# A new table of turns for two interleaved tiles in a perceiver block on one Trainium2 core

## The chip, the cores and the metric

The kernel runs on one core of one Trainium2 chip. A core has five engines that each take their own instructions in order: TensorE (PE in the profile; its weight loads are listed as PEld), VectorE (DVE), ScalarE (ACT), GpSimd (POOL) and SyncE (SP, which starts transfers). They meet through semaphores alone. The metric is the device time of one execution in microseconds (us); lower is better.

## The reference

128 sequences of 32 tokens with 256 features pass through two layers; every step adds its result to x:

```python
x = x + L0_xattn(layernorm(x), ctx)     # one head of 256 over 257 context rows, with q/k/v biases
x = x + L0_attn(layernorm(x))           # 16 heads of 16, causal, then an output projection
x = x + L0_ffn(layernorm(x))            # gate/up/down 256-1024-256, ternary weights, 8-bit activations
x = x + L1_xattn(ctx, layernorm(x))     # 16 heads of 16 over the 257 context rows (keys, values of ctx)
x = x + L1_attn(layernorm(x))           # 16 heads of 64, no mask
x = x + L1_ffn(layernorm(x))            # router, 2 of 8 experts, and a shared gated MLP
```

## The kernel before

**Tiles.** Four sequences make one tile of 128 tokens on the 128 partitions; there are 32 tiles. They run in two lanes, lane 0 and lane 1, each with its own half of the arena in SBUF and its own four banks of PSUM.

**Stages.** The "first" half of the program takes every tile through the first four lines of the reference, the "second" through the self-attention and the router, the "third" through the experts. Only the first half and the piece that joins it to the second are changed. Each tile of the first half has two parts: part 1 (tensor1, scalar1, vector1, gpsimd1) is cross-attention, self-attention and the first two thirds of the FFN; part 2 (tensor2 and so on) is the end of the FFN and the second cross-attention, "lattn", whose eight units of two heads' groups are numbered 0 to 7.

**What sets the order.** While one lane is in part 2 (the older tile, letter o), the other is in part 1 (the younger tile, y). Each part is written as a generator that yields after each step. The table ORDER holds, for each engine, a string of o and y: each letter lets the older or the younger generator go on by one step. So the table alone decides how the instructions of two tiles stand on each engine; the sequence inside one tile is that of the generators. skewed() builds a loop of 15 trips with two such passes in it (lane 0 older, then lane 1 older), and one more pass behind the loop: 31 passes with the strings of "first". joined() is the piece between the halves, with the strings of "between".

**Names of steps** that are used below, with their lines. On PE, of the younger tile: xt_ps1 and xt_ps2 (transposes, L528), q0_ps (L388), s1_ps (scores, L550), pt1_ps (L557), a1_ps (probabilities times context, L565 to L569), y1_ps (value projection, L401), qk_ps and v_ps (L388, L401), self_s (self-attention scores, L587 to L592), self_pt (L599), gate and up2 (L628). Of the older tile: hq_ps (transposes, L742), ffn_y (L748), v4.0 to v4.3 and k4.0 to k4.3 (values and keys of ctx, all at L381), q4 (L762), s4.0 to s4.7 (scores for the maxima, L682), l4 (L692 to L697), st4.0 to st4.7 (turned scores, L711 to L715), o4.0 to o4.7 (values, L732 to L735), y4 (output projection, L781). On ScalarE: a1_f (copy of a1, L788), vlf3 (L843), q4_h (cast, L846), k4h (L850), hqt (L788), self_p (L809), l4exp (L855), p4.0 to p4.7 (exponentials, L832), sel_act (L862), and xt5_hi (L1198) between the halves. On VectorE: x_1 (L923), bn_stats, bn_aggr, ln_var and xn of a layer norm (L886 to L892), k4f0 to k4f3 (copies, L1004), s4max0 to s4max7 (maxima, L1009), qk_f (L930), qe (L934), tops and self_shift (L940, L941), om4.0 to om4.7 with a reciprocal ahead of each (L1014, L1015), r3b0 and r3b1 (L977), amaxh (L978), sel (L1020), hq (L984, five short steps behind amaxh), x_4 (L1024).

The waits that matter here, in the code's words:

```python
need("a1_f")                 # ahead of y1_ps (L573)
need("vl_f", NB)             # ahead of k4.0 (L658)
need("s4_max", u - 1)        # ahead of s4.u, u >= 2 (L679): its bank is read by the maximum of s4.(u-2)
need("s4_max", UNITS)        # ahead of l4 (L688)
need("qe")                   # ahead of self_s (L584)
need("l4_exp")               # ahead of st4.1 (L707)
need("sel")                  # ahead of y4 (L779)
need("hq")                   # ahead of hq_ps (L740)
need("hqt")                  # ahead of ffn_y (L745)
```

Of the kernel before, what the change touches and what calls it, by code (L numbers as in the profile page):

```python
# [99 lines left out]
def each(names, n):  # L100

    return [name for _ in range(n) for name in names.split()]
# [4 lines left out]
        tensor="xt_ps1 q0_ps qbk_ps s1_ps pt1_ps a1_ps y1_ps".split(),  # L107
        scalar="xt1_f q0_hi q0_hi exps1 pt1_f a1_f".split(),
        vector="ln_var1 xn1 q0_lo q0_lo exp_bias1 p1_last x_1".split(),
        gpsimd="ln_rstd1 biased1".split()),  # L110
    "selfattn": dict(
        tensor="xt_ps2 qk_ps v_ps self_s self_pt o2_ps self_y".split(),
        scalar="xt2_f qe_act v2_f self_p pt2_f sel2_act sel2_act".split(),
        vector="ln_var2 xn2 qk_f qe self_shift p2_norm sel2 sel2".split(),
        gpsimd="ln_rstd2 biased2".split()),
    "ffn": dict(
        tensor="xq_ps gate_ps gate_ps up_ps up_ps".split(),
        scalar="xqt tanh tanh".split(),
        vector="ln_var3 xq hq".split(),
        gpsimd=["ln_rstd3"]),  # L120
    "ffn_out": dict(
        tensor="hq_ps ffn_y".split(),
        scalar=["hqt"]),
    "lattn": dict(
        tensor="v4_ps xt_ps4 v4_ps q4_ps v4_ps v4_ps vl_ps k4_ps k4_ps k4_ps k4_ps".split() + ["s4_ps"] * UNITS + "l4_ps st4_ps st4_ps".split()
        + each("o4_ps st4_ps", UNITS - 2) + "o4_ps o4_ps y4_ps".split(),
        scalar="v4_f xt4_f v4_f v4_f v4_f vl_f vl_f vl_f vl_f q4_h k4_h k4_h k4_h k4_h l4_exp".split() + ["p4"] * UNITS + ["sel_act"],
        vector="ln_var4 xn4 qbd4 qbd4 qbd4 qbd4 k4_f k4_f k4_f k4_f".split() + ["s4_max"] * UNITS + ["om4"] * UNITS + "sel x_4".split(),
        gpsimd="ln_rstd4 biased4".split()),
    "attn": dict(  # L130
        tensor="xt_ps5 qk5_ps qk5_ps".split() + each("qk5_ps self5_s", 2) + "self5_s self5_s v5_ps self5_pt".split(),
        scalar="xt5_hi self5_p v5_f pt5_f".split(),
        vector="ln_var5 xn5 xt5_lo".split() + each("qk5_f", GROUPS) + "self5_shift p5_norm".split(),
        gpsimd="ln_rstd5".split()),
    "attn_out": dict(
        tensor="o5_ps self5_y".split(),
        scalar="o5_hi o5_hi".split(),
        vector="o5_lo o5_lo x_5".split(),
        gpsimd=["biased5"]),
    "gate": dict(  # L140
        tensor="xt_ps6 gate6_ps sh_ps rank_ps z_ps".split(),
        scalar="xt6_hi exps6 tanh6 xs_row xs_row h_hi".split(),
        vector="ln_var6 xn6 xt6_lo exp_bias6 top_w chosen sh_f h_lo pair_at base".split(),
        gpsimd=["ln_rstd6"]),
    "rows_in": dict(tensor=["xt_ps7"], scalar=["xt7"], vector=["held7"]),
    "expert_in": dict(
        tensor="u1_ps u3_ps".split(),
        scalar=["tanh7"],
        vector="v7 h7 w7".split()),
    "expert_out": dict(  # L150
        tensor="ht_ps x2_ps".split(),
        scalar=["ht7"],
        vector="x2 pair7 y7".split()),
# [5 lines left out]
for _stage, _engines in STEPS.items():  # L159
    for _engine, _names in _engines.items():  # L160
# [12 lines left out]

ORDER = {
    "first": dict(
        tensor=("oyoyoyyooooyooyoyooooyoyooyooooyoooyoyooyooooooyyooyyooyoo"),
        scalar=("oyyyoooyoyooooooyooyoooyyoyooyoyyoooooyoyyooo"),
        vector=("yyyyoyoooooyyoyyyoyyooooyyoyyyoyoooyooooyooyyyyyooyyooyyyyoyoyyyooyyyyooyyooyyooyooyoyyyyyo"),
        gpsimd=("yoyyoooyoyo"),
        sync=("yyyyyyyyooo"),  # L180
    ),
    "between": dict(
        tensor=("oooyooooooooooooooooooooooyooyyooyyyyooyyooyoooooo"),
        scalar=("oooooooooooooooooyyyooyoyooyoooyyoyyoyoyoyy"),
        vector=("oyyyyyooooooooooooooooooooooyyoyoyooyoyoyyoyoyyyyooooyooooooyy"),
        gpsimd=("yoooooo"),
        sync=("ooo"),
# [2 lines left out]
        tensor=("ooyyyoyoyyyyyoyoyo"),  # L190
        scalar=("ooyooyooooyy"),
        vector=("yyyyooyoyoooooyyoooyooyooooyyoooyyooyoooooooo"),
        gpsimd=("yoooo"),
# [3 lines left out]
        tensor=("yooyo"),  # L197
        scalar=("oyo"),
        vector=("yyyoooo"),
        gpsimd=("oo"),  # L200
# [1740 lines left out]
```

## Time and profile before

| what | value |
|---|---|
| time, median of 3 runs | 3317.95 us (3310.37 to 3321.98) |
| the profiled execution | 3314.95 us, span 3313.1 us |
| PE busy over the span | 2682.2 us (81%) |
| PE weight loads | 2091.4 us (63%) |
| VectorE busy | 1882.8 us (57%) |
| ScalarE busy | 1045.7 us (32%) |
| GpSimd busy | 494.0 us (15%) |
| data moved | 153.57 MB, mean 46 GB/s |

Busy time is the time in which an engine executes; matmuls are pipelined and overlap, so a step's row can start before the row ahead of it has ended. A row of a timeline gives the start in us from the span's start, the length in us, the engine, the line, the operation, what it writes and reads, and the count of instructions merged in it; a bracket at its end gives how long the engine stood idle just before it and for whom. The granted clock of TensorE (PEclk) is a share of full speed: 1.0 is 2.4 GHz, 0.5 is 1.2 GHz.

### The profile page before, as it was taken

What the parts mean: (1) busy time and instruction counts of PE and PEld (TensorE: products, weight loads), DVE (VectorE), ACT (ScalarE), POOL (GpSimd) and SP (SyncE); (2) the same over time, 40 slices, a digit from 0 to 9 for tenths busy, and PEclk for the clock granted to TensorE, in tenths of its full rate; (3) what the DMA queues carried; (4) which work ended last, traced back from release to release, by engine and by line L of the source; (5) the groups of instructions that cost most, each with busy time, mean ns of one, the idle gap of its engine ahead of it and who ended that gap; (6) DMA issues with size and microseconds to landing.
All of it is one profiled execution on the core that took longest, in us unless ns stands there. A gap on an engine that the chain in (4) does not pass through costs nothing.

```text
span 3313.1 us, 114292 instructions
## 1 busy us (share of the span) xinstructions
PE 2682.2 (81%) x45688; PEld 2091.4 (63%) x45783; DVE 1882.8 (57%) x5000; ACT 1045.7 (32%) x2120; POOL 494.0 (15%) x616
## 2 busy tenths in 40 slices
PE   3788888888888888888888888788888888858883
PEld 3566666666666667667667666566766666646662
DVE  4555565555565565565665564555665556635555
ACT  1333333334333333333333333322222222212220
POOL 2111111111111111111111111011111111112221
PEclk9889999989889899899999898889999999979996
DMA  5011111111111111111111111300000000021225
GB/s 179 23 39 48 34 39 48 34 39 45 37 39 45 37 38 45 37 35 48 37 38 44 39 31 59 124 18 16 14 14 14 17 16 14 14 78 63 67 67 181
DMA packets 86140, 153.57 MB, mean 46 GB/s; under 512 B 11224, under 2 KB 39904, under 8 KB 84576
## 3 DMA queue, kind: packets, MB, share of 16 engines
q1 hardware_dynamic: 73136, 117.78, 11.7%
q0 software_dynamic: 6528, 17.87, 1.4%
q10 hardware_dynamic: 6192, 13.38, 1.1%
q8 instruction: 270, 4.42, 0.6%
q14 instruction: 14, 0.11, 0.0%
HBM read 120.37 MB, written 28.62 MB: 45 GB/s over the span
## 4 chain that ended last, share of the span: by engine, by line
issue 54%; PE 25%; DVE 8%; POOL 6%; ACT 3%; DVEq 2%; DMA 2%; SPq 0%; POOLq 0%; ACTq 0%
PE ps L381 15%; POOL mem L463 3%; PE ps L1479 2%; PE ps L1164 2%; POOL x L1036 2%; PE ps L1116 1%; POOL rstd L1030 1%; DVEq L1457 1%; DVE mem L1348 1%; DVE mem L1527 1%; DMA y_tok<-mem 1%; DVE mem L1322 1%; DVE mem L1378 1%; DVE mem L1379 1%; DVE mem L1382 1%
## 5 line engine op out<-in xcount | busy, mean ns | idle before, releaser
L381 PE MATMUL ps<-mem 128*128 128x256 f16 (+1 forms) x4224 | 567.6, 294 | 92.8 <-DVE mem L1348 83.5
L381 PEld LDWEIGHTS ps<-mem 128*128 128x128 f16 x4224 | 438.7, 106 | 183.3 <-DVE mem L1348 87.0
L788 ACT ACTIVATE mem<-ps 128x512 f32<-128x512 f32 (+3 forms) x320 | 177.4, 564 | 427.2 <-PE ps L742 135.7
L381 PE MATMUL ps<-xt,mem 128*128 128x128 f16 x4608 | 280.6, 220 | 29.9 <-DVE xt L1303 29.9
L381 PEld LDWEIGHTS ps<-xt,mem 128*128 128x128 f16 x4608 | 261.5, 98 | 42.9 <-DVE xt L1303 39.9
L1030 POOL TENSOR_TENSOR rstd<-var_eps,neg_half 128x1 f32<-128x1 f32 x128 | 70.1, 548 | 1202.1 <-DVE var_eps L889 1202.1
L463 POOL TENSOR_TENSOR mem<-mem 128x514 f16<-128x514 f32 x136 | 160.9, 1185 | 568.9 <-ACT mem L458 568.9
L1004 DVE COPY mem<-ps 128x514 f32<-128x514 f32 x128 | 88.8, 694 | 261.3 <-PE ps L381 261.3
L1014 DVE RECIPROCAL mem<-ps 128x64 f32<-128x64 f32 x256 | 142.4, 556 | 159.8 <-PE ps L735 158.2
L832 ACT ACTIVATE mem<-ps 128x512 f32<-128x512 f32 x256 | 152.3, 595 | 175.2 <-PE ps L715 175.2
L715 PE MATMUL ps<-mem 64*128 64x128 f32 x2048 | 200.7, 319 | 0.0
L715 PEld LDWEIGHTS ps<-mem 64*128 64x128 f32 x2048 | 148.7, 205 | 62.9 <-issue 62.9
L1479 PE MATMUL ps<-mem 128*128 x576 | 156.2, 395 | 34.5 <-ACT mem L1505 34.1
L711 PE MATMUL ps<-ident,neg_max 128*128 128x256 f16 x512 | 110.0, 300 | 67.0 <-DVE mem L1015 61.0
L1009 DVE TENSOR_REDUCE neg_max<-ps 128x2 f16<-128x514 f32 x256 | 161.1, 680 | 0.0
L1479 PEld LDWEIGHTS ps<-mem 128*128 128x128 f32 x576 | 99.1, 192 | 70.4 <-issue 62.5
L732 PE MATMUL ps<-mem,ones 128*32 128x64 f32 x4096 | 137.0, 219 | 3.0 <-issue 2.6
L732 PE MATMUL ps<-mem 128*32 128x64 f32 x4096 | 139.3, 226 | 0.0
L1423 POOL DMA_INDIRECT x_sorted<-mem,pair_u x64 | 64.1, 1001 | 482.5 <-DVE pair_u L1394 472.8
L569 PE MATMUL ps<-mem 128*128 128x32 f32 x1024 | 122.9, 275 | 0.0
L569 PEld LDWEIGHTS ps<-mem 128*128 128x128 f32 x1024 | 122.8, 197 | 0.0
L388 PE MATMUL ps<-xt,mem 128*128 128x128 f32 x768 | 121.1, 318 | 0.9 <-ACT xt L788 0.9
(256 smaller groups left out, 5036.4 us busy)
## 6 DMA issues: line engine op xcount, KB each, us to landing
mem<-in_ctx_t SPq DMA_DIRECT2D x136, 257.0 KB, 2.8
mem<-in_ctx_n SPq DMA_DIRECT2D x136, 256.0 KB, 3.5
mem<-x_sorted SPq DMA_DIRECT2D x74, 128.5 KB, 2.1
mem<-y_pairs SPq DMA_DIRECT2D x32, 256.0 KB, 3.8
mem<-in_experts ACTq DMA_DIRECT2D x7, 768.0 KB, 8.9
x<-in_x_tok SPq DMA_DIRECT2D x34, 128.0 KB, 3.6
x_mid<-x SPq DMA_DIRECT2D x32, 128.0 KB, 1.7
x<-x_mid SPq DMA_DIRECT2D x32, 128.0 KB, 2.0
```

The source lines that it names most:

```text
L381: last = pe.matmul(dst, a, b, start=i == 0 and j == 0, stop=i == n - 1 and j == 2)
L388: last = pe.matmul(dst[:, i * P:(i + 1) * P], weight[:, kc, oc * P:(oc + 1) * P], act[:, kc], start=(kc == 0), stop=(kc == 1))
L463: pool.tensor_tensor(ctx_tp[:, 1, :, b, :], stage_t[:, b % 2, :].rearrange("p (c m) -> p c m", c=C), ctx_tp[:, 0, :, b, :], ALU.subtract). ...
L569: last = pe.matmul(ps[:, 2, c * P + SEQ * b:c * P + SEQ * (b + 1)], ctx_nf[:, b, m, cols], pt1[:, toks], start=False, stop=(b == NB - 1 an ...
L711: pe.matmul(ps[:, 2 * c + i, 0:2 * P], neg_max[:, 2 * b + c, i:i + 1].to_broadcast([P, P]), ident16[:, :].unsqueeze(1).to_broadcast([P, 2, ...
L715: last = pe.matmul(ps[:, 2 * c + i, m * P:(m + 1) * P], kp[64 * i:64 * i + 64, c, b, m * P:(m + 1) * P], queries(c, b, i), start=False, st ...
L732: last = pe.matmul(dst, ones[:, 0:SEQ] if one else vp[:, b, m, feats], pt4[:, c, i, m, part], start=(m == 0 and not one), stop=False)
L788: act.activation(dst, src, ACT.Copy).then_inc(*did(done))
L832: act.activation(pt4[:, c].rearrange("p i m n -> p i (m n)"), ps[:, 2 * c:2 * c + 2, 0:2 * P], ACT.Exp, scale=64.0).then_inc(*did("p4"))
L1009: dve.tensor_reduce(neg_max[:, u, :], ps[:, 2 * c:2 * c + 2, 0:KEYS], X, ALU.max, negate=True).then_inc(*did("s4_max"))
L1014: yield from then(dve.reciprocal(recip[:, c], ps[:, 2 * c, 320:384]))
L1479: last = pe.matmul(ps[:, bank, 0:D], xt7[:, kc], mem[:, bass.ds(at_w + (EXPERTS_AT + 2 * D * kc + cols), D)], start=(kc == 0), stop=(kc == 1))
```

## The change

The strings of "first" for tensor, scalar, vector and gpsimd and the string of "between" for scalar are replaced. No instruction is added, removed or resized; the steps of two tiles stand in another order on four engines, in each of the 31 passes. Of the strings, two lines as an example:

```diff
-        gpsimd=("yoyyoooyoyo"),
+        gpsimd=("yoyoyoyooyo"),
```

On PE, in the order of a pass: ffn_y goes ahead of xt_ps1, v4.0 ahead of q0_ps, xt_ps4 and v4.1 ahead of s1_ps, y1_ps ahead of k4.0, xt_ps2 ahead of s4.0, s4.4 ahead of v_ps, self_s ahead of s4.7, and o4.7 ahead of up2. On ScalarE: v4f0 ahead of the two q0_hi, exps1 ahead of v4f1, pt1_f ahead of v4f2, a1_f ahead of vlf3 and q4_h, xqt ahead of the last context cast; between the halves xt5_hi behind p4.0. On VectorE: xn4 ahead of the two q0_lo; x_1, bn_stats2 and what follows it ahead of the copies k4f0 to k4f2, each by one or two places; qe ahead of s4max5; tops ahead of s4max7; rcp4.7 and om4.7 ahead of r3b1, and sel ahead of amaxh. On GpSimd: bias4 ahead of rstd2 and bias2 ahead of the second context remainder.

On PE, in the middle of a pass: L565 and L569 are a1_ps, L401 is y1_ps, L381 with 257 columns are k4.0 and k4.1.

```order
 L565 MATMUL ps<-mem 128x128
 L569 MATMUL ps<-mem 128x32 x8
+L535 REGISTER_ALU
+L401 MATMUL ps<-mem,op 128x256 x2
 L634 REGISTER_ALU x2
 L381 MATMUL ps<-mem 128x257 x12
-L535 REGISTER_ALU
-L401 MATMUL ps<-mem,op 128x256 x2
 L634 REGISTER_ALU
 L381 MATMUL ps<-mem 128x257 x12
```

y1_ps moved from behind k4.0 to right behind a1_ps. Next on PE, the end of the score stage: L592 is self_s, L682 is s4.7, L692 and L697 are l4.

```order
 L592 MATMUL ps<-qk_f,mem 64x32 x32
 L634 REGISTER_ALU
+L682 MATMUL ps<-mem 128x257 x2
+L634 REGISTER_ALU
 L692 MATMUL ps<-ident,neg_max 32x128 x16
 L697 MATMUL ps<-mem 32x128 x16
```

s4.7 moved from ahead of self_s to behind it. On VectorE at the same place, before: four maxima (s4max2 to s4max5, L1009), qe (L934), two maxima, tops (L940), self_shift (L941).

```order
L1009 TENSOR_REDUCE neg_max<-ps 128x2
L869 REGISTER_ALU
L1009 TENSOR_REDUCE neg_max<-ps 128x2
L869 ISA
L934 TENSOR_SCALAR mem<-qk_f,cst 128x8x32
L869 REGISTER_ALU
L1009 TENSOR_REDUCE neg_max<-ps 128x2
L869 REGISTER_ALU
L1009 TENSOR_REDUCE neg_max<-ps 128x2
L940 TENSOR_REDUCE small<-ps 128x16
L876 REGISTER_ALU
L941 TENSOR_TENSOR mem<-ps,small 128x512
```

And now, from s4max4 on:

```order
L1009 TENSOR_REDUCE neg_max<-ps 128x2
L869 ISA
L934 TENSOR_SCALAR mem<-qk_f,cst 128x8x32
L869 REGISTER_ALU
L1009 TENSOR_REDUCE neg_max<-ps 128x2
L869 REGISTER_ALU
L1009 TENSOR_REDUCE neg_max<-ps 128x2
L940 TENSOR_REDUCE small<-ps 128x16
L869 REGISTER_ALU
L1009 TENSOR_REDUCE neg_max<-ps 128x2
L876 REGISTER_ALU
L941 TENSOR_TENSOR mem<-ps,small 128x512
```

qe has one maximum fewer ahead of it, and tops moved ahead of the last maximum. On VectorE at the end of a pass, before: r3b1 (L977), the reciprocal and om4.7, amaxh (L978), sel (L1020), and the first of the short steps towards hq (L980).

```order
L977 TENSOR_TENSOR mem<-mem,ps 128x512
L869 REGISTER_ALU
L1014 RECIPROCAL mem<-ps 128x64
L876 REGISTER_ALU
L1015 TENSOR_TENSOR mem<-ps,mem 128x2x32
L876 REGISTER_ALU
L978 TENSOR_REDUCE small<-mem 128x1
L869 ISA
L1020 SCALAR_TENSOR_TENSOR mem<-mem,cst 128x256
L876 REGISTER_ALU
L980 TENSOR_SCALAR small<-small 128x1
```

And now:

```order
L1014 RECIPROCAL mem<-ps 128x64
L876 REGISTER_ALU
L1015 TENSOR_TENSOR mem<-ps,mem 128x2x32
L876 REGISTER_ALU
L869 REGISTER_ALU
L977 TENSOR_TENSOR mem<-mem,ps 128x512
L869 ISA
L1020 SCALAR_TENSOR_TENSOR mem<-mem,cst 128x256
L876 REGISTER_ALU
L978 TENSOR_REDUCE small<-mem 128x1
L876 REGISTER_ALU
L980 TENSOR_SCALAR small<-small 128x1
```

om4.7 moved ahead of r3b1, and sel ahead of amaxh.

## Rows read from the trace of the kernel before

**Rows 1.** Waits of PE, 100 to 2060 us: total, times, longest.

```profile
PE ps L781 <- DVE mem L1020: 77.0, 31, 2.5
...
PE ps L711 <- ACT mem L855: 3.1, 4, 0.8
```

**Rows 2.** Stretches: length, busy by engine (count), granted clock, DMA share, GB/s.

```profile
120.00:2050.00 1930.00, 1650.41 (x28615) 1271.33 (x28705) 1121.10 (x2803) 722.14 (x1417) 271.64 (x338) 0.92 0.14 40
1489.60:1492.90 3.30, 3.30 (x16) 2.81 (x17) 0.91 (x2) 0.38 (x1) 0.00 (x0) 0.50 0.50 160
...
1520.90:1523.60 2.70, 2.70 (x59) 1.71 (x58) 1.89 (x3) 1.11 (x2) 0.00 (x0) 0.50 0.19 70
1707.00:1711.00 4.00, 3.03 (x76) 1.91 (x68) 3.01 (x5) 1.60 (x3) 0.00 (x0) 1.00 0.15 50
```

**Rows 3.** Timeline of all engines, middle of a pass: a1, its copy, k4.0, y1.

```profile
1504.36 1.87 PE L569 MATMUL ps<-mem 128*128 128x32 f32 x16
...
1506.06 1.49 PE L381 MATMUL ps<-mem 128*128 128x257 f16 x12
1506.26 0.38 ACT L788 ACTIVATE op<-ps 128x256 f32<-128x256 f32 x1 [1.61 <-PE ps L569]
...
1507.38 1.03 PE L401 MATMUL ps<-mem,op 128*128 128x256 f32 x4
```

**Rows 4.** Timeline of PE in the score stage of the same pass.

```profile
1515.43 0.40 PE L682 MATMUL ps<-mem 64*128 64x257 f16 x4
1515.76 1.13 PE L401 MATMUL ps<-mem,xt 128*128 128x256 f32 x4
1516.96 0.29 PE L682 MATMUL ps<-mem 64*128 64x257 f16 x2
...
1519.24 0.39 PE L587 MATMUL ps<-causal_b,identb 128*128 128x256 bf16 x2 [0.27 <-DVE mem L934]
1519.57 1.35 PE L592 MATMUL ps<-qk_f,mem 32*64 32x32 f32 x64
1520.85 0.62 PE L692 MATMUL ps<-ident,neg_max 128*32 128x128 f16 x16
```

**Rows 5.** Timeline of VectorE in the same stretch.

```profile
1516.15 2.48 DVE L1009 TENSOR_REDUCE neg_max<-ps 128x2 f16<-128x514 f32 x4
1518.55 0.64 DVE L934 TENSOR_SCALAR mem<-qk_f,cst 128x256 f32<-128x256 f32 x1
1519.11 1.28 DVE L1009 TENSOR_REDUCE neg_max<-ps 128x2 f16<-128x514 f32 x2
1520.98 0.69 DVE L940 TENSOR_REDUCE small<-ps 128x16 f32<-128x512 f32 x1 [0.59 <-PE ps L592]
```

**Rows 6.** Timeline of PE in another pass: k4.0, and later st4.1.

```profile
1690.78 2.60 PE L381 MATMUL ps<-mem 128*128 128x257 f16 x12
...
1709.77 0.39 PE L711 MATMUL ps<-ident,neg_max 128*128 128x256 f16 x2 [0.78 <-ACT mem L855]
```

**Rows 7.** Timeline of VectorE at the end of a pass.

```profile
1544.84 0.69 DVE L977 TENSOR_TENSOR mem<-mem,ps 128x512 f32<-128x512 f32 x1
1545.45 0.55 DVE L1014 RECIPROCAL mem<-ps 128x64 f32<-128x64 f32 x1
1546.03 0.22 DVE L1015 TENSOR_TENSOR mem<-ps,mem 128x64 f32<-128x64 f32 x1
1546.17 1.21 DVE L978 TENSOR_REDUCE small<-mem 128x1 f32<-128x1024 f32 x1
1547.30 0.47 DVE L1020 SCALAR_TENSOR_TENSOR mem<-mem,cst 128x256 f32<-128x256 f32 x1
1547.69 0.20 DVE L980 TENSOR_SCALAR small<-small 128x1 f32<-128x1 f32 x1
```

**Rows 8.** Timeline of PE, then of ScalarE, in the same stretch.

```profile
1547.83 2.08 PE L781 MATMUL ps<-mem 128*128 128x256 f32 x4 [2.48 <-DVE mem L1020]
...
1546.29 0.51 ACT L862 ACTIVATE mem<-mem,cst 128x256 f32<-128x256 f32 x1 [2.46 <-DVE mem L1015]
```

More of the change, by code:

```diff
@@ L175 @@
     "first": dict(
-        tensor=("oyoyoyyooooyooyoyooooyoyooyooooyoooyoyooyooooooyyooyyooyoo"),
-        scalar=("oyyyoooyoyooooooyooyoooyyoyooyoyyoooooyoyyooo"),
-        vector=("yyyyoyoooooyyoyyyoyyooooyyoyyyoyoooyooooyooyyyyyooyyooyyyyoyoyyyooyyyyooyyooyyooyooyoyyyyyo"),
-        gpsimd=("yoyyoooyoyo"),
+        tensor=("ooyoyyooyooyooyyooooyooyoooyooyooooyoyooyooooooyyooyyoooyo"),
+        scalar=("oyoyyoyoyoooooyooooyoooyyoyooyoyyooooyooyyooo"),
+        vector=("yyyyoyooooooyyyyyoyyoooyyyoyyoyooooyoooyooyoyyyyooyyooyyyyoyoyyyooyyyyooyyooyyooooyoyyyyyyo"),
+        gpsimd=("yoyoyoyooyo"),
         sync=("yyyyyyyyooo"),
@@ L183 @@
         tensor=("oooyooooooooooooooooooooooyooyyooyyyyooyyooyoooooo"),
-        scalar=("oooooooooooooooooyyyooyoyooyoooyyoyyoyoyoyy"),
+        scalar=("oooooooooooooooooyyooyyoyooyoooyyoyyoyoyoyy"),
         vector=("oyyyyyooooooooooooooooooooooyyoyoyooyoyoyyoyoyyyyooooyooooooyy"),
```

## Prediction, made before the changed kernel ran

> **What bounds the kernel now.** I read the page's busy shares first, then the waits of the PE, the timeline of three engines at three places of one pass, and the granted clock by stretches. TensorE is busy for most of the long loop of the first half [rows 2], and it takes its instructions in the written order, so each of its waits is time lost unless something else was going to hold it up anyway. The largest one is y4 waiting for the vector step sel: 31 times, 77.0 us in all, 2.48 us each [rows 1]. 31 is also the number of passes that the changed table governs (15 trips of two, and the last one behind the loop); every pass takes some 62 to 63 us, and the same wait recurs to within hundredths. So one pass can be worked out and multiplied by 31. Stretches in which a wait stands before and after the change need no care; what counts is where a PE step now asks for something before it exists.
>
> I take one pass for two places and the end of the next for the third, and put the new order beside the times of the old. From the rows I use three small hand-over times: a PE step starts 0.05 to 0.06 us after the vector or scalar step that it waits for (sel ends at 1547.77, y4 starts at 1547.83 [rows 7, 8]); another engine starts 0.03 to 0.06 us after a PE step (self_s ends at 1520.92, tops starts at 1520.98 [rows 4, 5]); and a vector step that needs nothing of its neighbour starts 0.08 us before that one ends [rows 5].
>
> **Place 1, y1 ahead of k4.0.** Before, PE ends a1 at 1506.23 and has gone on with k4.0 at 1506.06 without a break; meanwhile ScalarE copies a1's result (1506.26, 0.38 us), and y1, which needs that copy, finds it done at 1507.38 [rows 3]. Now y1 follows a1 at once. It can start 0.05 us behind the copy's end at 1506.64, so at 1506.69, against 1506.06 for the step that stood there: 0.63 us of idle PE. That ScalarE step was itself moved ahead of vlf3 and q4_h, but it has waited for a1 and not for these (1.61 us idle before it [rows 3]), so it starts no earlier. k4.0 needs vlf3, which now stands behind the copy; y1 holds PE for 1.03 us meanwhile, and that covers one short copy. What the earlier y1 buys is the chain x_1, the layer norm, xn2, xt_ps2; before, none of its PE steps had to wait for it in steady state, so there is nothing to buy. Bounds: 0.44 (the copy and one hand-over) to 0.75 us. I take 0.63: 31 x 0.63 = 19.5 us.
>
> **Place 2, the eight score products.** The score s4.4 needs the bank that the third row maximum frees. The four maxima from 1516.15 follow each other at 0.60 us (2.48 = 3 x 0.60 + 0.68), so the third is over at 1516.83, and s4.4 started at 1516.96 [rows 4, 5]. Before, v_ps (1.13 us) filled PE until then; now s4.4 stands ahead of v_ps, PE is idle from 1515.83 to about 1516.9, and v_ps comes after. s4.5 and s4.6 then follow with their banks free. On VectorE qe now comes after three of those maxima and not four, so it ends 0.60 us earlier, at 1518.58, and self_s starts at 1518.64 and not 1519.24. It lasts 1.68 us (1519.24 to 1520.92 [rows 4]): end 1520.32. Now VectorE takes tops (0.69 us) ahead of the last maximum: tops from 1520.38 to 1521.07, the maximum from 1520.99 to 1521.67. PE has done s4.7 long before, and its next step l4 needs all eight maxima: it starts at 1521.73. Before, the last maximum was over at 1520.39 and l4 started at 1520.85, right behind self_s [rows 4, 5]. So l4 comes 0.88 us later. Self_shift behind it comes some 0.1 us earlier, and the rest of the self-attention was not what PE waited for.
>
> One thing can hide this: st4.1 waits for the scalar step l4exp, which stands behind self_p. Four times in the loop that wait exists already (3.1 us, 0.78 us each [rows 1, 6]), in passes where the clock was full there (1.00 from 1707 to 1711, against 0.50 from 1520.9 to 1523.6 [rows 2]). In these the later l4 costs nothing. Bounds: 0 (hidden in all) to 0.95 us (with the longer hand-over of 0.13 us seen ahead of s4.4). I take 0.88 in 27 passes and nothing in four: 23.8 us.
>
> **Place 3, the end of a pass.** up2 goes behind o4.7, the maker of om4.7 ahead of r3b1, and sel ahead of the 1.21 us reduction amaxh. Before [rows 7]: r3b1 1544.84, reciprocal 1545.45, om4.7 1546.03 to 1546.25, amaxh 1546.17 to 1547.38, sel 1547.30 to 1547.77, and the next one of the chain at 1547.69. Now: o4.7, which no longer has up2 ahead of it, is there for the reciprocal where r3b1 stood, 1544.88 to 1545.43, om4.7 1545.47 to 1545.69, r3b1 1545.65 to 1546.34, the ScalarE selection (0.51 us, 0.04 us after om4.7 [rows 8]) 1545.73 to 1546.24, sel 1546.30 to 1546.77, amaxh 1546.69 to 1547.90, the next at 1547.94. So y4 starts near 1546.83, 1.0 us earlier. But what PE does next, hq_ps, waits for hq at the end of this same vector chain, and the chain is 0.25 us later, because sel used to fill the gap between the dependent steps and now stands in the path. Hence y4's wait shrinks and hq_ps's grows by more. Behind hq_ps the swap of ffn_y and xt_ps1 gives little: one needs hqt and the other xn1, and both came at the same time. v4.0 ahead of q0, xn4 ahead of q0lo, exps1 ahead of v4f1 lie in a stretch where PE has no wait; they cost nothing while PE there stays dense: q4 and v4.2 still stand between s1 and pt1 and cover its softmax. If that cover were gone, the wait would be at pt1 and inside the range. Bounds of place 3: 0 (sel finds another gap) to 0.47 us (the whole of sel). I take 0.25: 31 x 0.25 = 7.8 us.
>
> The Trainium skill (Perfetto Trace Analysis, Optimization Strategy) advises finding the gaps on the engine that is to be improved, seeing what it waits for, and making that start sooner. Taken by itself, that speaks for this edit, since y4's gap is the largest: it would give 31 x 1.0 = 31 us back and not cost 7.8. By the rows the next gap takes it.
>
> The rest (POOL's biases, xqt ahead of a context cast that nothing in the pass asks for, xt5_hi behind p4.0 between the halves, whose user on VectorE stood behind two splits anyway) I put at nothing, within 0.3 us a pass.
>
> **Sum.** 19.5 + 23.8 + 7.8 = 51.1 us. The profiled execution took 3314.95 us (span 3313.1), so 3366.0; it lies 3.0 us under the median of the runs shown, 3317.95. Between the two, I say 3368 us.
>
> **Rivals.**
> Hidden score stage: if the wait for l4exp takes over in all passes, place 2 goes: 51.1 - 23.8 = 27.3, 3342 us. For it: four passes show that wait. Against: in the others st4.1 went straight on.
> More slow clock: new idle follows a1. In a few passes the clock already falls there, and k4.0 took 2.60 us and not 1.49 [rows 3, 6]. In 27 more passes it would cost 27 x 1.11 = 30 us: 3396. For it: the idle time at places 1 and 2 grows. Against: where the clock fell at k4.0 it did not fall at l4, so part comes back. The Trainium skill (TensorE: Matmul & The Clock Gate, What's actually happening) says that the throttled state is the default and activity releases it; that speaks for this rival, and rows 2 agree that slow stretches follow sparse ones.
> The other side, a clock that stays up: if y4's long gap, now cut in two, no longer lets the clock fall at the start of a pass, 3.3 us at 0.50 [rows 2] shrink by at most 1.65 us a pass, 51 us: 3315, no change. If the slow 2.7 us at l4 went as well, another 1.35 x 31 = 42: 3273, faster. It decides from a gain of 1.65 us a pass. For it: the longest single gap falls from 2.5 to about 2 us. Against: idle time does not shrink at either place.
> The gap counts by itself: y4's 31 us come back: 3366 - 31 - 7.8 = 3327. Against it stands hq, worked out above.
>
> **Numbers.** Forecast (all three places, 3350 to 3385) 0.59; hidden score stage 0.13; more slow clock 0.11; clock that stays up 0.13 (faster 0.08, no change 0.05); the gap by itself 0.04, on the edge of what counts as no change. A measurement of this kernel tells about 0.3% (10 us) from no change. So faster 0.09, same 0.07, slower 0.84. The range from 3334 to 3402 takes in the forecast, the hidden stage and the extra slow clock, and leaves out the clock that stays up and the gap by itself.
>
> **What would show it.** Among the PE waits: y4 near 1.5 us, hq_ps between 1.2 and 2.2 us (with y4 slow or fast), a new one of y1 for ScalarE's copy near 0.5 us 31 times, a new one of s4.4 for a maximum near 1.1 us, and of l4 near 1.2 us for the last maximum. Wrong: no wait at y1 (then its copy came by another way), l4 going on right behind s4.7, hq_ps starting as early as before, or a granted clock over the loop clearly above or below 0.92.

## The result, and the profile after

The changed kernel takes 3382.8 us (median of 8 runs, 3381.2 to 3387.9), the kernel before 3320.1 us in the runs taken beside it: a ratio of 1.019, 95% interval 1.0177 to 1.0203. That is slower by about 63 us, where 50 were forecast (3368 us). The total is near the forecast because two errors nearly cancelled, so the places have to be read one at a time.

First the page after: the span, the busy time of each engine (us, share of the span, instructions), and the granted clock of TensorE in 40 slices.

```profile
span 3377.8 us, 114292 instructions
## 1 busy us (share of the span) xinstructions
PE 2679.8 (79%) x45688; PEld 2084.0 (62%) x45783; DVE 1875.3 (56%) x5000; ACT 1044.3 (31%) x2120; POOL 493.5 (15%) x616
...
PEclk9888988998998998998999989899999999979996
```

The busy times are those of before within 8 us, and the granted clock looks the same too. On this page the change is almost invisible. The waits of TensorE after, in the loop (line, released by; us in total, times, longest), answer to [rows 1]:

```profile
PE ps L742 <- DVE mem L984: 73.4, 32, 4.8
PE ps L711 <- DVE mem L1015: 58.5, 63, 0.9
PE ps L781 <- DVE mem L1020: 45.3, 31, 1.5
PE ps L692 <- DVE neg_max L1009: 37.0, 31, 1.2
PE ps L748 <- ACT mem L788: 35.7, 32, 1.1
PE ps L682 <- DVE neg_max L1009: 35.0, 31, 1.1
...
PE ps L401 <- ACT op L788: 14.7, 31, 0.5
```

Every wait that was forecast is there with the forecast length: y1 (L401) for its copy, 0.47 us, 31 times; s4.4 (L682) 1.13; l4 (L692) 1.20; y4 (L781) down from 2.48 to 1.46, and hq_ps (L742) now waits 2.21 in a pass. And st4.1's wait for l4exp (L711 for L855, [rows 1]) is gone from the list. What the list of waits can't show is how fast the work between the waits went. For that, one pass on the timeline of TensorE after (start, length, line, what it writes and reads, count; idle time ahead of it): a1, y1, the four k4, s4.4, l4 and st4.0.

```profile
1550.99 1.87 PE L569 MATMUL ps<-mem 128*128 128x32 f32 x16
1553.33 1.82 PE L401 MATMUL ps<-mem,op 128*128 128x256 f32 x4 [0.47 <-ACT op L788]
1554.94 6.50 PE L381 MATMUL ps<-mem 128*128 128x257 f16 x48
...
1565.95 0.28 PE L682 MATMUL ps<-mem 64*128 64x257 f16 x2 [1.13 <-DVE neg_max L1009]
...
1570.42 0.41 PE L692 MATMUL ps<-ident,neg_max 128*32 128x128 f16 x16 [1.20 <-DVE neg_max L1009]
1570.77 1.10 PE L697 MATMUL ps<-mem 64*32 64x128 f32 x32
1571.80 0.61 PE L711 MATMUL ps<-ident,neg_max 128*128 128x256 f16 x2
```

y1 takes 1.82 us and not 1.03 as in [rows 3]. The same stretch by its granted clock, and two passes at l4 (stretch, length, busy time of each engine, PEclk, DMA share, GB/s), the loop as a whole first:

```profile
120.00:2115.00 1995.00, 1653.71 (x28626) 1267.37 (x28715) 1111.77 (x2799) 721.92 (x1420) 270.47 (x337) 0.91 0.13 39
1553.30:1556.60 3.30, 3.27 (x12) 2.31 (x13) 0.97 (x3) 1.29 (x2) 0.00 (x0) 0.55 0.60 173
1570.40:1573.40 3.00, 2.98 (x58) 1.95 (x58) 2.20 (x4) 1.23 (x2) 0.00 (x0) 0.55 0.32 88
1636.70:1639.20 2.50, 2.45 (x34) 1.67 (x24) 1.63 (x3) 1.42 (x3) 0.00 (x0) 1.00 0.18 67
```

Over the loop 0.91 against 0.92 in [rows 2]. But at y1 and k4.0 the clock is at its lower level in nearly the whole stretch, and so it is in all of the 30 passes that I followed; before, in 3 of 31. At l4 it is low in one pass and full in the next: 15 of 30, against some 27 of 31 before. The time at the lower level grew little, from 10.8 to 11.9 us a pass; above all it lay elsewhere, over other work.

The mean time of a pass from the start of one step to the start of another (over 29 passes of each trace, us) puts a size on it. The last four columns are experiments that follow; "low at a1" counts the passes with a slow stretch at a1, y1 or k4.0, "low at l4" those with one at l4.

| stretch | before | after | place 1 alone | place 2 alone | place 3 alone | places 2 and 3 |
|---|---|---|---|---|---|---|
| a1 to k4.1 (place 1) | 6.40 | 8.54 | 8.54 | 6.69 | 7.03 | 7.09 |
| k4.1 to s4.2 | 7.19 | 7.13 | 7.28 | 7.19 | 7.19 | 7.13 |
| s4.2 to st4.2 (place 2) | 12.23 | 12.01 | 11.61 | 11.76 | 11.75 | 12.08 |
| st4.2 to st4.7 | 14.33 | 14.37 | 14.33 | 14.42 | 14.36 | 14.34 |
| st4.7 to hq_ps (place 3) | 7.77 | 7.95 | 7.77 | 7.77 | 7.96 | 7.96 |
| hq_ps to a1 | 14.67 | 14.81 | 15.29 | 14.54 | 14.86 | 14.58 |
| pass | 62.58 | 64.81 | 64.81 | 62.36 | 63.15 | 63.17 |
| low at a1 | 3 of 31 | 30 of 30 | 30 of 30 | 9 of 31 | 14 of 30 | 15 of 30 |
| low at l4 | 27 of 31 | 15 of 30 | 0 of 30 | 9 of 31 | 15 of 30 | 15 of 30 |

Of the 2.23 us that a pass lost, 2.14 lie at place 1 (0.63 forecast), -0.22 at place 2 (+0.77 forecast, 0.88 in 27 of 31 passes), +0.18 at place 3 (+0.25 forecast) and +0.14 in the stretch behind hq_ps. 31 passes at 2.23 are 69 us; the span grew by 64.7. The profiled execution of the kernel before was 5 us faster than the median of its runs, so differences of traces come out somewhat larger than those of times.

These means hide the main point, as each mixes passes with the slow stretch in them and passes without. Taken apart (us; means over the six kernels of the table above, of which every pass lies within 0.2 us except as said below):

| stretch | full clock, old order | full clock, with the place | slow stretch in it, old order | slow stretch in it, with the place |
|---|---|---|---|---|
| a1 to k4.1 (place 1) | 6.23 | 6.97 | 7.90 | 8.54 |
| s4.2 to st4.2 (place 2) | 11.60 | 11.40 | 11.92 | 12.70 |
| st4.7 to hq_ps (place 3) | 7.77 | 7.96 | 7.77 | 7.96 |

The full clock with place 1 is from one pass of the changed kernel; the kernel below whose idle time is filled has 12 more, with the same time. Before, 7 of the 30 passes had a slow stretch twice as long at place 2 and took 13.36. So a single slow stretch at l4 cost 0.32 us in the old order and costs 1.3 with place 2, one at a1 costs 1.6 to 1.7, and one that reaches over y4, ahead of hq_ps, costs nothing there. At an equal clock the places cost 0.64 to 0.74, 0.78 or -0.20, and 0.19 us: close to the forecast's prices. What it had wrong is in which passes and over which work the clock would be low.

### The profile page after: what moved, and what is told of

The parts are those of the page before. It is cut to its first block, busy times and chain, and to the rows that moved or that the text cites. A ratio compares the mean times of both kernels' runs of the same rounds, so it can differ in the third digit from the quotient of the medians.

```text
span 3377.8 us, 114292 instructions
## 1 busy us (share of the span) xinstructions
PE 2679.8 (79%) x45688; PEld 2084.0 (62%) x45783; DVE 1875.3 (56%) x5000; ACT 1044.3 (31%) x2120; POOL 493.5 (15%) x616
## 4 chain that ended last, share of the span: by engine, by line
PE 67%; DVE 16%; issue 7%; ACT 5%; DMA 2%; DVEq 2%; SPq 0%; ACTq 0%; POOL 0%; POOLq 0%
PE ps L381 25%; PE ps L715 5%; PE ps L732 4%; PE ps L401 4%; PE ps L569 3%; PE ps L388 3%; PE ps L711 3%; PE ps L1479 2%; PE ps L1164 2%; PE ps L735 2%; PE ps L748 2%; DVE mem L1014 2%; DVE neg_max L1009 1%; ACT mem L788 1%; PE ps L1116 1%
## 5 line engine op out<-in xcount | busy, mean ns | idle before, releaser
L381 PE MATMUL ps<-mem 128*128 128x256 f16 (+1 forms) x4224 | 597.7, 305 | 93.0 <-DVE mem L1348 83.8
L381 PEld LDWEIGHTS ps<-mem 128*128 128x128 f16 x4224 | 459.6, 110 | 208.8 <-DVE mem L1348 87.3
L381 PE MATMUL ps<-xt,mem 128*128 128x128 f16 x4608 | 280.6, 220 | 29.9 <-DVE xt L1303 29.9
L381 PEld LDWEIGHTS ps<-xt,mem 128*128 128x128 f16 x4608 | 261.5, 98 | 42.8 <-DVE xt L1303 39.8
L715 PE MATMUL ps<-mem 64*128 64x128 f32 x2048 | 191.6, 308 | 0.0
L715 PEld LDWEIGHTS ps<-mem 64*128 64x128 f32 x2048 | 141.0, 195 | 60.0 <-issue 60.0
L923 DVE SCALAR_TENSOR_TENSOR x<-ps,small,x 128x256 f32<-128x256 f32 x32 | 15.5, 484 | 277.3 <-PE ps L401 256.9
L1009 DVE TENSOR_REDUCE neg_max<-ps 128x2 f16<-128x514 f32 x256 | 164.1, 683 | 8.5 <-PE ps L682 8.5
L711 PE MATMUL ps<-ident,neg_max 128*128 128x256 f16 x512 | 106.8, 293 | 63.5 <-DVE mem L1015 59.8
L569 PE MATMUL ps<-mem 128*128 128x32 f32 x1024 | 122.9, 275 | 0.0
L569 PEld LDWEIGHTS ps<-mem 128*128 128x128 f32 x1024 | 122.8, 197 | 0.0
```

The costliest lines, as they stand in the source:

```text
L381: last = pe.matmul(dst, a, b, start=i == 0 and j == 0, stop=i == n - 1 and j == 2)
L569: last = pe.matmul(ps[:, 2, c * P + SEQ * b:c * P + SEQ * (b + 1)], ctx_nf[:, b, m, cols], pt1[:, toks], start=False, stop=(b == NB - 1 an ...
L711: pe.matmul(ps[:, 2 * c + i, 0:2 * P], neg_max[:, 2 * b + c, i:i + 1].to_broadcast([P, P]), ident16[:, :].unsqueeze(1).to_broadcast([P, 2, ...
L715: last = pe.matmul(ps[:, 2 * c + i, m * P:(m + 1) * P], kp[64 * i:64 * i + 64, c, b, m * P:(m + 1) * P], queries(c, b, i), start=False, st ...
L1009: dve.tensor_reduce(neg_max[:, u, :], ps[:, 2 * c:2 * c + 2, 0:KEYS], X, ALU.max, negate=True).then_inc(*did("s4_max"))
```

## Experiments

**Theory A.** The idle time that place 1 puts behind a1 lets the granted clock fall at y1 and k4.0 in every pass; this, and not the idle time itself, is most of the 63 us. **Theory B.** Each place costs what the prediction gave it, 19.5, 23.8 and 7.8 us.

### The three places one by one

The kernel before with place 1 alone, on TensorE, ScalarE and VectorE (the string of TensorE is shown: one o and one y changed places).

```diff
-        tensor=("oyoyoyyooooyooyoyooooyoyooyooooyoooyoyooyooooooyyooyyooyoo"),
+        tensor=("oyoyoyyooooyooyyoooooyoyooyooooyoooyoyooyooooooyyooyyooyoo"),
...
```

> Place 1 alone: y1 ahead of k4.0 on TensorE, the copy of a1 ahead of vlf3 on ScalarE, the vector steps behind y1 ahead of the key casts. Theory A (after's trace: the idle time behind a1 lets the granted clock fall at y1 and k4.0 in every pass; the stretch from a1 to k4.1 grew by 2.14 us a pass): y1 near 1.8 to 2.1 us and k4.0 near 2.0 to 2.5 us in nearly all of 31 passes, about 66 us if nothing comes back, about 45 us if the clock then stays up at l4: 3365 to 3385. Theory B (the prediction's term: 0.63 us of idle and no more): 31 x 0.63 = 19.5 us, near 3338, with k4.0 near 1.49 us in most passes.

Measured: 3383.0 us, 1.0175 times the kernel before (1.0154 to 1.0196), 60 us slower. This one place gives nearly the whole of the loss, and in the table the stretch from a1 to k4.1 is 8.54 us in both kernels. As the clock was full at l4 in every pass, st4.1's wait is seen bare. Waits of TensorE in this kernel:

```profile
PE ps L711 <- ACT mem L855: 23.7, 31, 0.8
PE ps L401 <- ACT op L788: 14.7, 31, 0.5
```

Every pass now has the wait for l4exp, 0.76 us, of which [rows 1] had four. That matters for place 2. The full clock at l4 gives 0.62 us a pass back (s4.2 to st4.2), but hq_ps to a1 grew by as much: before, about 1.1 us of the slow time at the end of a pass lay over y4 and the wait behind it, where it cost nothing, as hq_ps waits for its vector chain anyway; here nearly all of it lies behind hq_ps, 6.8 us against 5.5. The slow time of a whole pass is 10.6 us, no more than before.

The changed kernel with place 1 put back on TensorE, ScalarE and VectorE (the string of GpSimd stays the changed one), so that places 2 and 3 and the small moves are left:

```diff
-        tensor=("ooyoyyooyooyooyyooooyooyoooyooyooooyoyooyooooooyyooyyoooyo"),
+        tensor=("ooyoyyooyooyooyoyoooyooyoooyooyooooyoyooyooooooyyooyyoooyo"),
...
```

> The changed kernel with place 1 put back on TensorE, ScalarE, VectorE and GpSimd. Theory A: the 2.14 us a pass from a1 to k4.1 go, 66 us less than the changed kernel's 3383, but the clock falls again at l4, where place 2 then pays its 0.88 us: 3317 to 3345. Theory B: only 19.5 us less, near 3363.

Measured: 3333.2 us, 1.0037 (1.0022 to 1.0052): 50 us come back from the changed kernel, not 19.5.

Place 2 alone:

```diff
-        tensor=("oyoyoyyooooyooyoyooooyoyooyooooyoooyoyooyooooooyyooyyooyoo"),
+        tensor=("oyoyoyyooooyooyoyooooyoyoooyooyooooyoyooyooooooyyooyyooyoo"),
...
```

> Place 2 alone: s4.4 ahead of v_ps, self_s ahead of s4.7 on TensorE, qe and tops earlier on VectorE. The prediction's term: 0.88 us a pass where the clock falls at l4, in 27 passes, 24 us: near 3343, with a wait of s4.4 near 1.1 us and of l4 near 1.2 us. The other reading (in the changed kernel the stretch from s4.1 to st4.2 changed by -0.2 us a pass): the later l4 is hidden or given back by the clock there, no change, near 3318.

Measured: 3309.2 us, 0.9954 (0.9928 to 0.998): 14 us faster, where the prediction had 24 us slower. Its waits came (L692 for the last maximum 37.9 us, 32 times), but TensorE's timeline behind l4, in a pass of this kernel with the full clock there, goes on without a break:

```profile
1517.67 0.41 PE L692 MATMUL ps<-ident,neg_max 128*32 128x128 f16 x16 [1.20 <-DVE neg_max L1009]
1518.01 0.67 PE L697 MATMUL ps<-mem 64*32 64x128 f32 x32
1518.61 0.39 PE L711 MATMUL ps<-ident,neg_max 128*128 128x256 f16 x2
1518.93 0.72 PE L715 MATMUL ps<-mem 64*128 64x128 f32 x8
1519.58 0.39 PE L711 MATMUL ps<-ident,neg_max 128*128 128x256 f16 x2
```

The second L711 is st4.1, 1.91 us behind l4's start. ScalarE's rows of self_p (L809) and l4exp (L855), first in the kernel before in the pass of [rows 4], where l4 started at 1520.85, then in this kernel:

```profile
1522.43 0.63 ACT L809 ACTIVATE mem<-mem 128x512 f32<-128x512 f32 x1 [4.60 <-DVE mem L941]
1522.96 0.58 ACT L855 ACTIVATE mem<-ps 128x512 f32<-128x512 f32 x1
```

```profile
1518.25 0.63 ACT L809 ACTIVATE mem<-mem 128x512 f32<-128x512 f32 x1 [2.77 <-DVE mem L941]
1518.79 0.59 ACT L855 ACTIVATE mem<-ps 128x512 f32<-128x512 f32 x1
```

l4exp stands behind self_p, which waits for VectorE's self_shift. Before, it started 2.11 us after l4; with place 2, 1.12 us after it. So at the full clock, where st4.1 waited for l4exp in the old order, the 0.8 us by which l4 comes later are taken out of that wait, and the stretch gets 0.20 us shorter. At the lower clock it is not so. Here is a pass of this kernel with the slow stretch at l4 (l4 and st4.1), behind it st4.1 of the kernel before in the pass of [rows 4]:

```profile
1454.92 0.41 PE L692 MATMUL ps<-ident,neg_max 128*32 128x128 f16 x16 [1.20 <-DVE neg_max L1009]
...
1457.99 0.61 PE L711 MATMUL ps<-ident,neg_max 128*128 128x256 f16 x2
```

```profile
1523.96 0.39 PE L711 MATMUL ps<-ident,neg_max 128*128 128x256 f16 x2
```

The clock in these two passes of this kernel:

```profile
1454.90:1458.00 3.10, 3.08 (x59) 1.96 (x59) 2.19 (x4) 1.23 (x2) 0.00 (x0) 0.55 0.35 90
1517.60:1520.60 3.00, 2.93 (x68) 1.91 (x68) 2.23 (x5) 1.73 (x3) 0.00 (x0) 1.00 0.32 88
```

At the lower clock st4.1 comes 3.1 us after l4 in both orders: in the old one l4exp had ended at 1523.54, 0.4 us ahead of st4.1, so the matmuls between set its time and not the chain. The later l4 is paid then, 12.70 us from s4.2 to st4.2 against 11.92. The gain of place 2 alone goes with the number of passes that are slow at l4: 9 of 31, where 27 were before. Why the clock fell there less often, no run shows.

Place 3 alone:

```diff
-        tensor=("oyoyoyyooooyooyoyooooyoyooyooooyoooyoyooyooooooyyooyyooyoo"),
+        tensor=("oyoyoyyooooyooyoyooooyoyooyooooyoooyoyooyooooooyyooyyoooyo"),
...
```

> Place 3 alone: o4.7 ahead of up2, its normalization ahead of r3b1, sel ahead of amaxh. The prediction's term: hq 0.25 us later in each of 31 passes, 8 us, near 3327, y4's wait near 1.5 us and hq_ps's near 2.2 us. Rival (y4's gap counts by itself): 31 us less, near 3288. Rival (a shorter longest gap keeps the clock up at the start of a pass): up to 51 us less, near 3268.

Measured: 3332.8 us, 1.003 (1.0018 to 1.0042), 10 us slower. Waits of TensorE in this kernel:

```profile
PE ps L742 <- DVE mem L984: 73.4, 32, 4.8
...
PE ps L781 <- DVE mem L1020: 45.3, 31, 1.5
```

y4's wait loses 32 us against [rows 1] and hq_ps's, 27.7 us in the kernel before, gains 46. In the table the stretch itself costs 0.19 us a pass, 6 us. A surprise lies beside it: nothing was changed at a1, yet the clock fell there in 14 of 30 passes.

### Is it the idle time, or y1's new position?

The kernel before, with TensorE standing still behind a1 until the copy is there, and then k4.0 and y1 in the old order (the string of TensorE gets one y more behind a1).

```diff
                 need("a1_f")
+                yield
                 by_token(pe, ps[:, 3, 0:D], w1("v0", C, D), op).then_inc(*did("y1_ps"))
```

> The kernel before with one wait more: TensorE stands still behind a1 until ScalarE's copy of a1 is there, and then goes on in the old order (k4.0, then y1). It has the idle time of place 1 without the new position of y1. Theory A (the idle time behind a1 lets the clock fall there in every pass): k4.0 at 2.0 to 2.6 us in nearly all passes, 45 to 66 us: 3365 to 3385. Theory B (y1 itself, ahead of k4.0, makes the cost): only the idle time, 31 x 0.47 to 0.63 = 15 to 20 us, near 3338.

Measured: 3384.2 us, 1.0177 (1.0144 to 1.0209): the whole loss, with y1 where it was. A pass of this kernel on TensorE: a1, k4.0, y1.

```profile
1553.26 1.87 PE L569 MATMUL ps<-mem 128*128 128x32 f32 x16
1555.77 2.49 PE L381 MATMUL ps<-mem 128*128 128x257 f16 x12 [0.64 <-ACT op L789]
1558.05 1.74 PE L401 MATMUL ps<-mem,op 128*128 128x256 f32 x4
```

The idle time is 0.64 us, a little more than place 1 has (0.47): k4.0 starts 2.51 us after the start of a1's last group (L569), against 1.70 in [rows 3]; in the changed kernel y1 starts 2.34 us after it, 0.64 later, as the prediction worked out (0.63). Behind it k4.0 takes 2.49 us and not 1.49, y1 1.74 and not 1.03 [rows 3], and the clock fell here in 29 of 30 passes.

The changed kernel with work that nothing reads in the idle time:

```diff
+                pe.matmul(ps[:, 3, 0:D], xt[:, 0], w1("v0", C, D)[:, 0], start=True, stop=True)
                 need("a1_f")
```

> The changed kernel with a product of two matmuls of 128x256 (half of y1's size) put in TensorE's queue between a1 and y1; its result is overwritten by y1, nothing reads it. It fills the 0.47 us for which y1 waits. Theory A: the clock no longer falls at y1 and k4.0; of the 2.14 us a pass some 1.6 go, 31 x 1.6 = 50 us less than the changed kernel, near 3335; up to 3360 if the slow stretch goes to l4 in the passes where it is fast now. Theory B (the order costs this whatever the clock does): no change or up to 5 us more, 3383 to 3388.

Measured: 3339.7 us, 1.0044 (1.0027 to 1.006), 43 us less than the changed kernel (49 by the two ratios), for two matmuls more a pass. TensorE in a pass (a1, the added work at L573, y1):

```profile
1526.29 1.87 PE L569 MATMUL ps<-mem 128*128 128x32 f32 x16
1528.00 0.68 PE L573 MATMUL ps<-mem,xt 128*128 128x256 f32 x2
1528.63 1.13 PE L401 MATMUL ps<-mem,op 128*128 128x256 f32 x4
```

The clock still fell at a1 in 18 of 30 passes, about as often as with place 1 undone (15), and at l4 in 4. The times of these two kernels lie within 7 us. And y1 still starts 2.34 us after the start of a1's last group, as in the changed kernel: its delay is all still there, so the 43 us are no idle time won back. The slow time of a pass fell from 11.9 to 9.4 us; half of that, an estimate by the two levels of the clock, is about 1.3 us a pass, 39 us. Theory A stands in the main, though the fill brings the clock back in some passes only; theory B falls at place 1.

### Filling the larger gap at the end of a pass

The same question at y4's wait, with real work: v4.0 of the other tile asks for nothing late, and moves from behind ffn_y to ahead of y4 (its copy on ScalarE stays behind ffn_y, and the table of turns follows).

```diff
+                pe.wait_ge(s[f"vector_chain1_{lane}"], total(t, VECTOR_CHAIN[1], 26))
+                yield from keys_to_values(pe, t, 0)
...
-                yield from keys_to_values(0)
...
```

> The kernel before with one real product moved into y4's wait: v4.0 of the other tile, which asks for nothing late, stands ahead of y4 instead of behind ffn_y. Theory (the gap at the end of a pass can be filled, since hq's vector chain stays as it is and the product no longer stands in the dense part): v4.0's 1.3 us a pass come back, 40 us, near 3280. Rival (the vector chain of the other tile bounds the pass, so the idle time only moves to another wait): no change, near 3320.

Measured: 3278.6 us, 0.9863 (0.9828 to 0.9898), as expected. With v4.1 moved too, between hq_ps and ffn_y:

```diff
                 last.then_inc(*did("hq_ps"))
                 yield
+                yield from keys_to_values(pe, t, 1)
...
-                yield from keys_to_values(1)
...
```

> As the run with one product moved, and v4.1 moved too, between hq_ps and ffn_y, where TensorE waits for the copy of hq's transpose. Theory: up to 1.1 us a pass more than with one product, 2.4 us in all, 74 us: 3245 to 3260. Rival (another wait takes the place): as with one product, or no gain at all.

Measured: 3174.6 us, 0.9545 (0.9515 to 0.9575). This beats both kernels by far, and the expectation by 70 us. The loop in this kernel, and the wait of xt_ps1 (L528) with one product moved and with two:

```profile
120.00:1910.00 1790.00, 1580.57 (x28696) 1203.14 (x28689) 1132.25 (x2801) 717.27 (x1415) 271.57 (x338) 0.98 0.14 43
```

```profile
PE ps L528 <- DVE xn L895: 43.7, 31, 1.5
```

```profile
PE ps L528 <- DVE xn L895: 5.5, 25, 0.2
```

With one product the layer norm behind hq_ps was the next wait, 1.4 us a pass; v4.1 fills it. And the loop's clock is 0.98. From 61.34 to 58.17 us a pass, 1.2 us are that wait, and most of the rest is the clock: the low time in a pass falls from 6.2 to 2.6 us, half of which is time gained.

How much the clock gives without any moved work:

```diff
+                for c in (0, 1, 0, 1):
+                    pe.matmul(ps[:, 3, 0:D], xt_f[:, c], w1("xo", C, D)[:, c], start=True, stop=True)
                 need("sel")
```

> The kernel before with a product of eight matmuls of 128x256 (twice y4's size), whose result nothing reads, put between o4.7 and y4, in a bank that is free there: about 2.0 of the 2.49 us for which y4 waits are filled, and no real work is moved. Theory (the idle time is what lets the clock fall at the end of each pass, and the slow stretch then lies over hq_ps, ffn_y and q0): the work behind y4 runs at the full clock, 1.65 to 2.3 us a pass, 51 to 70 us: 3250 to 3275. Rival (the gain of the two kernels with moved products came from the moved work alone): no change, near 3322.

Measured: 3303.8 us, 0.9946 (0.9932 to 0.9961), 21 us and not 51 to 70. A miss, and the windows and waits of this kernel tell of what:

```profile
120.00:2040.00 1920.00, 1693.25 (x28987) 1293.28 (x28986) 1124.35 (x2808) 723.23 (x1421) 271.73 (x338) 0.95 0.14 40
1541.40:1545.00 3.60, 2.03 (x21) 1.77 (x22) 1.51 (x7) 1.41 (x2) 0.55 (x1) 1.00 0.47 122
```

```profile
PE ps L528 <- DVE xn L894: 46.6, 31, 1.5
PE ps L742 <- DVE mem L986: 34.5, 32, 4.8
...
PE ps L783 <- DVE mem L1022: 17.6, 32, 0.6
```

In this stretch hq_ps and ffn_y run at the full clock, which was 0.50 in [rows 2]. But the slow time behind y4 didn't go: it fell from 6.5 to 2.5 us a pass, as in 22 of 31 passes a stretch of it comes some 5 to 8 us after y4 instead. What the faster steps gain goes in part to longer waits for VectorE, 11 us more at xt_ps1 (35.8 before) and 7 us more at hq_ps, and in part to the stretch at a1, where the clock fell in 9 passes and not in 3. A full clock pays only where the work behind it doesn't then wait for another engine.

### The places again, where the clock hardly falls

Place 2 on top of the kernel with two products moved:

```diff
-        tensor=("ooyoyoyyoooyoyoyooooyoyooyooooyoooyoyooyooooooyyooyyooyoyo"),
+        tensor=("ooyoyoyyoooyoyoyooooyoyoooyooyooooyoyooyooooooyyooyyooyoyo"),
...
```

> The kernel with two products moved (3175 us), with place 2 added. The prediction's term: 0.88 us a pass wherever no clock hides it, 27 us: near 3202. The other reading, from place 2 alone (it ran 13 us less than before: l4 comes later, but st4.1's wait for l4exp and the slow clock at l4 go): 10 to 20 us less, 3155 to 3165.

Measured: 3173.6 us, 0.9559 (0.9532 to 0.9585), no different from the 3174.6 without it. Neither number came; 27 us more are out, and so is a further gain. The clock was low at l4 in 12 of 30 passes and full in 18, so that place 2's two prices nearly cancel (s4.2 to st4.2 takes 0.16 us more a pass). Place 1 on top of it:

```diff
-        tensor=("ooyoyoyyoooyoyoyooooyoyooyooooyoooyoyooyooooooyyooyyooyoyo"),
+        tensor=("ooyoyoyyoooyoyyoooooyoyooyooooyoooyoyooyooooooyyooyyooyoyo"),
...
```

> The kernel with two products moved (3175 us), in which the clock hardly falls any more in the loop, with place 1 added. Theory A (the idle time behind a1 lets the clock fall there by itself, whatever went before in the pass): about 60 us more, near 3235. Theory B (the clock falls at a1 only when it has also fallen at the start of the pass; otherwise the idle time alone counts): 31 x 0.47 = 15 us more, near 3190.

Measured: 3238.1 us, 0.9752 (0.9725 to 0.9779): 63 us more than without place 1 (69 by the two ratios), as theory A had it. The slow stretch at a1 is back in 21 of 31 passes (none without place 1), and one at the start of a pass in 20 (6 without).

## Why the prediction was right or wrong

**Place 1 (0.63 us a pass, 19.5 us): mis-sized.** The idle time was right: y1 starts 0.64 us later behind a1 than k4.0 did, and at an equal clock the stretch costs 0.64 to 0.74. The step that failed is the sum "31 x 0.63", which prices the step by its idle time alone. Place 1 alone cost 60 us, 1.95 us a pass; what is left beside the idle time, some 40 us, goes with the clock, which was low at y1 and k4.0 in 30 of 30 passes and not in 3, at 1.6 us each. The rival "more slow clock" named this mechanism, with k4.0 at 2.60 us as its evidence, and got 0.11. It was also priced too low, at 30 us: it counted k4.0 and not y1, which ran slowly as well. Its own objection held too (no slow stretch at l4 where there was one at k4.0), but the 0.62 us that came back there were lost again behind hq_ps. The Trainium skill (TensorE: Matmul & The Clock Gate, What's actually happening) was cited beside that rival for the throttled state as the default. These traces agree in part: the clock stood at 0.55 behind the new idle time, but l4, with the same steps and waits ahead of it, ran at the lower level in some 27 of 31 passes before and in none with place 1 alone. That slow stretches follow sparse ones, as the prediction read there, isn't in [rows 2]: they show the stretches themselves and not what went ahead.

**Place 2 (0.88 us in 27 passes, 23.8 us): right by the pass, wrong in the count of passes.** The waits of s4.4 and l4 came as worked out, and l4 came 0.7 to 0.8 us later. At the lower clock the stretch then took 0.78 us more, against 0.88 forecast, and at the full clock 0.20 less, against nothing. The failed step is "in 27 passes": it took the slow stretches to stay where they were. They lay at l4 in 15 of 30 passes of the changed kernel and in 9 of 31 with place 2 alone, which even gained 14 us. So the rival "hidden score stage" is right for the passes at the full clock, as the prediction said of four of them, and not for the others; "the rest of the self-attention was not what PE waited for" holds in the slow ones alone. Places 2 and 3 together against place 3 alone, with 15 slow passes at l4 in each, show place 2 with the clock held alike: 12.08 against 11.75 us, although the two times (3333.2 and 3332.8 us) don't differ, as 0.28 us came back behind hq_ps.

**Place 3 (0.25 us a pass, 7.8 us): right.** 0.19 us in the trace, 10 us alone. y4's gap shrank by two fifths, and hq took it, so the rival by which the gap counts by itself is out, and with it what the advice of the Trainium skill (Perfetto Trace Analysis, Optimization Strategy) would have given there, taken by itself.

**The clock that stays up** didn't happen in the changed kernel (0.91 over the loop). That test in the prediction, a clock clearly off 0.92, could not have found the error: slow stretches moved from l4, where one cost 0.32 us, to y1 and k4.0, where one costs 1.6, at nearly the same mean.

**The sum.** 51.1 us forecast, 63 measured, inside the range; but 41 us too little at place 1 and 37 too much at place 2 make it so, and that is luck. The places don't simply add up either: 60.3, -13.5 and +10.1 are 56.9, and 2 and 3 together cost 10.5 and not -3.4. In the table that difference lies at a1 and l4, where 15 and 15 passes are slow and not 9 and 9 as with place 2 alone. That run also keeps the small moves (ffn_y, v4.0 and the rest), which no run has by themselves.

**Still open:** what decides where in a pass the slow stretches lie: why place 2 alone has them at l4 in 9 passes, and why place 3, and places 2 and 3 together, make the clock fall at a1 in about half of the passes, when nothing was changed there. The lengths of the passes differ between these kernels too; no run separates the two.

## What to carry to other kernels

Price an idle gap on TensorE by its length and by the work right behind it at half the clock; read the granted clock place by place, since its mean can stay still while the slow stretches move from waits to work. When a step is costed because it comes later, do it at either clock, with everything that the next step waits for: here one move cost 0.78 us at the lower clock and gained 0.20 at the full one. Don't count on the slow stretches staying where they are after an edit. And the gaps worth attacking are best filled with independent work rather than reordered: two products moved into two waits gave 4.5%.

## What the runs showed of the hardware

After an idle gap of 0.47 to 0.64 us behind a1, the granted clock was at its lower level in 29 or 30 of 30 passes of three kernels, over some 3 us of dense matmuls, and in 21 of 31 with two products moved; 0.68 us of matmuls that nothing reads, put into the gap, brought 43 us back. I had not expected a gap of that size, in a loop with TensorE busy 83% of the time, to decide two thirds of a change's cost. But the length of a gap doesn't decide it alone: with two products moved TensorE still waits about 1.1 us at y4 and 1.0 at hq_ps in each pass, and the clock fell behind hq_ps in 6 of 31.
